# Moving the softmax-denominator gathers to ScalarE's DMA queue, and a new planned duration for GpSimd's guard

## The edit

The two gather DMAs of `norm_gather` are issued by ScalarE instead of SyncE, with the same waits, right behind the copy into `den` in ScalarE's order. In the plan, each DMA adds 0.5 us to the clock of the engine that issues it. The planned duration of the guard rises from 0.4 to 0.8 us; the instruction itself is the same.

```diff
     def q_guard(sm, F, v1):
         nb = F // 16
         return sch.add("gpsimd", (lambda g: g.tensor_scalar(
             sm[1][:, 0:nb], sm[0][:, 0:nb], 6e-12, 1.0 / UNIT, Alu.max,
-            Alu.mult)), waits=[(sDVE, v1)], inc=sPOOL, cost=0.4)
+            Alu.mult)), waits=[(sDVE, v1)], inc=sPOOL, cost=0.8)
...
             for h in range(2):
-                d = dma("sync", sDN[k],
+                d = dma("scalar", sDN[k],
                         dn[k].ap()[64 * h:64 * h + 64, 0:w],
                         den.ap()[64 * h:64 * h + 1, a:b]
                         .rearrange("o (p f) -> o p f", f=w), ws)
```

## The program it belongs to

```python
attn = softmax(where(causal, rope(q) @ rope(k).T / sqrt(64), -1e9))
x = x + (attn @ v) @ Wo + bo              # q, k, v from layernorm(x)

def fp4_quant_dequant(x):                 # blocks of 16 on the last dim
    scale = maximum(max(abs(xb)) / 6.0, 1e-12)
    idx = searchsorted(MID, abs(xb / scale))
    return GRID[idx] * sign(xb) * scale

def fp4_linear(x, w):
    return einsum(fp4_quant_dequant(x), fp4_quant_dequant(w))

h = silu(fp4_linear(z, w_gate)) * fp4_linear(z, w_up)   # z = layernorm(x)
x = x + fp4_linear(h, w_down)
```

## The kernel as it stood

| | us |
|---|---|
| median of 3 runs | 1238.89 |
| lowest, highest | 1235.24, 1327.96 |
| the profiled execution's own time | 1239.67 |
| its span, the slowest core (0) | 1238.1 |
| spans of the eight cores | 1213.1 to 1238.1 |
| busy PE, DVE, ACT, POOL | 1059.5, 1008.3, 765.2, 145.5 |

### One profiled run, no edit

One profiled execution on the slowest core, in us unless ns is written; L12 is line 12 of the kernel. 1 busy time (PEld: TensorE's weight loads), 2 busy tenths in 40 slices (PEclk: granted clock), 3 DMA queues, 4 the chain that ended last, 5 costly groups with the idle time before them and its releaser, 6 DMA issues.

```text
span 1238.1 us, 18170 instructions; the slowest of 8 cores (1213.1 to 1238.1 us)
## 1 busy us (share of the span) xinstructions
PE 1059.5 (86%) x6065; PEld 448.1 (36%) x6112; DVE 1008.3 (81%) x1067; ACT 765.2 (62%) x1000; POOL 145.5 (12%) x229
## 2 busy tenths in 40 slices
PE   1798989996698888886699479999999999999996
PEld 0343333332233222222133135444444444444443
DVE  4498998687598989898776369999999999998985
ACT  3477979894688879797756344444444444444442
POOL 1001111111111121112320000000000000000000
PEclk9899999998798989896899789999999999999998
DMA  8947676668567675578799710000000001000000
GB/s 215 258 89 169 152 180 148 159 142 126 142 162 166 135 147 126 122 175 247 164 248 253 258 49 18 35 34 28 28 33 35 35 34 35 34 35 35 17 18 34
DMA packets 110747, 139.94 MB, mean 113 GB/s; under 512 B 77536, under 2 KB 81856, under 8 KB 109760
## 3 DMA queue, kind: packets, MB, share of 16 engines
q1 hardware_dynamic: 99248, 105.09, 33.5%
q0 software_dynamic: 9680, 27.40, 10.7%
q10 hardware_dynamic: 1728, 6.29, 1.6%
HBM read 96.29 MB, written 27.13 MB: 100 GB/s over the span
## 4 chain that ended last, share of the span: by engine, by line
DVE 31%; PE 22%; issue 16%; ACT 13%; DMA 12%; POOL 3%; SPq 1%; DVEq 1%; ACTq 0%; POOLq 0%
PE ps L690 5%; PE ps L980 5%; DVE h_u L317 4%; DVE h_u L1361 4%; DMA dn<-den 4%; DVE sm_bm L300 3%; ACT PT L964 3%; PE ps L938 3%; DVE h_y L335 3%; DVE h_u L330 3%; ACT h_y L322 3%; PE ps L661 2%; PE ps L1330 2%; DVE sm_bm L312 2%; DMA x_t<-x 2%
## 5 line engine op out<-in xcount | busy, mean ns | idle before, releaser
L964 ACT ACTIVATE PT<-ps,nb 128x1024 bf16<-128x1024 f32 (+1 forms) x320 | 302.5, 1005 | 37.8 <-PE ps L945 28.7
L322 ACT ACTIVATE h_y<-h_u 128x1024 f32<-128x1024 f32 (+1 forms) x48 | 47.4, 986 | 228.8 <-DVE h_u L317 228.8
L1330 PE MATMUL ps<-wgT,xqT 128*128 128x512 bf16 (+1 forms) x768 | 170.8, 366 | 6.3 <-ACT h_u L1352 4.7
L1374 PE MATMUL ps<-wdT,hqT 128*128 128x512 bf16 x704 | 164.4, 383 | 6.3 <-ACT hqT L1303 6.3
L1330 PE MATMUL ps<-wuT,xqT 128*128 128x512 bf16 (+1 forms) x768 | 168.6, 362 | 0.0
L980 PE MATMUL ps<-PT,vat 128*64 128x512 bf16 (+3 forms) x640 | 123.1, 383 | 47.2 <-ACT PT L964 25.7
L690 PE MATMUL ps<-xlT,wqk 128*128 128x512 bf16 x481 | 123.2, 399 | 17.3 <-ACT PT L964 13.0
L938 PE MATMUL ps<-qk 64*128 64x512 bf16 (+3 forms) x640 | 115.2, 368 | 25.6 <-DVE qk L735 14.8
L980 PE MATMUL ps<-PT,ones 128*64 128x512 bf16 (+3 forms) x640 | 116.0, 364 | 0.0
L330 DVE SCALAR_TENSOR_TENSOR qx<-qy,qx 128x1024 f32<-128x1024 f32 (+1 forms) x68 | 81.0, 1191 | 28.7 <-ACT qy L322 28.5
L1330 PEld LDWEIGHTS ps<-wuT,xqT 128*128 128x128 bf16 x768 | 75.5, 98 | 78.1 <-issue 2.1
(11 more groups left out here) (91 smaller groups left out, 1538.1 us busy)
## 6 DMA issues: line engine op xcount, KB each, us to landing
qx<-wu SPq DMA_DIRECT2D x22, 512.0 KB, 4.4
qx<-wg SPq DMA_DIRECT2D x22, 512.0 KB, 5.3
x_a<-x SPq DMA_DIRECT2D x16, 512.0 KB, 16.9
qx<-wd SPq DMA_DIRECT2D x16, 512.0 KB, 4.4
x_t<-x POOLq DMA_DIRECT2D x16, 512.0 KB, 8.5
out<-x_t SPq DMA_DIRECT2D x16, 512.0 KB, 2.6
sw<-qk SPq DMA_DIRECT2D x56, 128.0 KB, 2.4
rb<-rscr POOLq DMA_DIRECT2D x28, 256.0 KB, 5.2
```

The source lines that it names most:

```text
L322: return act((lambda c: c.activation(y[:, 0:F], u[:, 0:F], AFT.Abs, scale=2.0 ** 22)), [(sDVE, v4)] + list(y_free))
L964: exp_a[n] = act((lambda c: c.activation(PT[j].ap()[:, :, o:512], sc[:, :, o:512], AFT.Exp, bias=nb12.ap(), scale=0.125)), ws, cost=0.31 + ...
L1330: ins = te.matmul(bank[:, 0:cn], xqT[t % 2].ap()[:, kc, :], w.ap()[:, n0:n1, kc, :], start=(kc == 0), stop=(kc == KC - 1))
L1374: ins = te.matmul(psO[:, nh * 512:(nh + 1) * 512], hqT[q % 2].ap()[:, jj, :], wdT.ap()[:, 4 * nh:4 * nh + 4, j, :], start=(j == 0), stop=( ...
```

## Forecast, written ahead of the run

In attention it took no engine to be full and the waiting between engines to cost the time. From 1238.9 us it took 14 for the gathers, added 5 for ScalarE's issue, took 10 for the guard: 1220 us, 1200 to 1243 in 8 of 10.

## On the chip

Change in run time: -1.3%.

The change makes the kernel faster by a little over one per cent. The median is 1222.95 us (1214.07 to 1226.23, 4 runs) against 1237.63 us for the kernel before, a ratio of 0.9874 with a 95% interval of 0.9825 to 0.9923. Ratios use fast runs alone, while medians are of all runs: in some runs of either kernel the time is some per cent longer, often with the cores of one die at a lower granted clock. Timed again later beside the kernel before, the change gave 1218.59 us, a ratio of 0.9883 (0.9805 to 0.996).

What follows compares the result with a forecast made beforehand.

Steps and rivals of the forecast that it cites:

- the main mechanism: Attention: gathers issued from ScalarE leave up to 3.7 us earlier, shortening the copy's wait and TensorE's wait for copies.
- the account of the guard: Attention, VectorE before reciprocals: a longer planned guard lets another step in; about 20 us of waits go, 10 at the end.
- The 14 us counted for the gathers: Attention: gathers issued from ScalarE gain 14 us of the 20.3 us TensorE's products waited for copies on core 0.
- Most of the long flight was that company: Gathers in attention: their long flight came mostly from standing behind SyncE's loads, stores and transposes; no separate size.
- The price on ScalarE: ScalarE in attention: issuing eleven pairs of gathers, with a wait for its own copy, takes 15.5 us, 5 on the path.
- The slow rival: Attention: ScalarE's issue starves TensorE for 15.5 us, the new order delays as much again; 1268 us, chance 0.05 (slower by over 2%).

## Looking back

### Why the prediction was right

It said 1220 us (1200 to 1243) and the measured median is 1222.95 us. The direction, the size and the main mechanism held; the account of the guard did not, and that its 10 us came out near the measured effect was luck.

**The main cause.** The gain is the end of a stall between pairs of heads: the next pair's first copy into `den` waited for the last pair's gathers, and TensorE's products waited for that copy. Most of it lay at one place. At the end of the third pair, on every core, SyncE issued the gathers 2.7 to 3.7 us after the copy, behind a transpose and a store, and the next copy waited 13.4 us on average; with the change they leave within 0.1 us and it waits 5.5 us. Over the whole of attention TensorE's wait for these copies fell from 18.1 to 7.3 us (means over the cores), and attention ended 15.5 us earlier: 11.4 us of idle time on TensorE and 4.1 us of busy time for the same products, at a granted clock of 0.944 instead of 0.926. With only that wait taken away from the kernel before, and the gathers left with SyncE, the kernel was 0.90% faster (0.45 to 1.35%) and attention ended 9.5 us earlier, while VectorE went on waiting for the same gathers. That VectorE's wait costs something too is seen there: on two cores it still held TensorE up for 16.6 us, by way of ScalarE.

**The 14 us counted for the gathers, less 5 for ScalarE's issue.** The net of 9 us was near: with the gathers moved to ScalarE, also in the plan, and the guard as before, the kernel was 0.64% faster (0.14 to 1.13%), 7.9 us of 1238.9. With the issuing queue alone changed and the order held, it was 0.29% (-0.27 to 0.85%), which holds 9 us and nothing alike. TensorE's waits for copies fell by 13.4 us on core 0 in the whole change, where 14 were counted, and by 10.8 us on average. The issue delay did go, as said: 3.7 us to 0.08 at the third pair's end.

**"Most of the long flight was that company"** on SyncE's queue is only half borne out. The longest time from issue to landing on each core, on average, fell from 16.1 to 11.7 us, and with the change's order but SyncE as issuer it was 16.1 again; yet with the guard alone, SyncE still issuing, it was 12.1. So the queue alone does not set the long flights; what does was not tried. The median stayed at 4.9 us (mean over the cores, before and after); with the issuing queue alone changed it was 5.8 us, and the longest 11.6. The Trainium skill, page "DMA: Bandwidth & Descriptors", section "Issuing engines are not separate DMA queues", says that DMAs issued by several engines run on the same 16 DMA engines and interleave, so that another issuer saves issue time only. The medians agree with it; the shorter tail is more than it would give, but since SyncE has it too with the guard alone, it need not come from the issuer.

**The price on ScalarE, 5 us on the path,** was not isolated. A pair of gathers takes 1.12 us of ScalarE's time, not the 1.41 us that SyncE took: 12 us for eleven pairs. TensorE's waits for probabilities (three kinds together, means over the cores) were 45.3 us before and 45.7 after, so no price is visible; but they were 53.0 us when the copy's wait was removed and ScalarE issued nothing, so these waits also grow when another one goes, and the two can't be told apart here. The slow rival, ScalarE starving TensorE, did not come; its 1268 us was also mis-added, as 15.5 us twice on 1238.9 make 1269.9.

**The guard is the step that failed.** It said that a longer planned guard lets the plan put another step in between and that about 20 of VectorE's 31.3 us of guard waits would go, 10 us of them at the end. The guard alone did give 0.79%, 9.8 us, but not in that way: its waits fell from 32.0 to 25.8 us alone and to 28.1 in the whole change (29.8 on the core of the 31.3). What the new order did was to put the third pair's gathers ahead of the transpose in SyncE's list, so that they left at once there too: the waits for copies fell from 18.1 to 10.9 us, and attention ended 11.1 us earlier, 4.7 us of it idle time of TensorE and 6.4 us busy time, at a granted clock of 0.946 instead of 0.926. The clock is not only the stall's doing. With the copy's wait absent from both orders, six cores had no such stall of 16.6 us; there the guard's order ended attention 2.1 us earlier with 2.6 us more idle time and 4.7 us less busy time on TensorE. The number was right by mechanisms that the prediction did not have. The guard also comes at a cost that the prediction left out: with it alone, the FFN began 82.7 us after attention instead of 78.6.

**The two parts need each other in one respect.** The order of the whole change with the gathers left to SyncE gained 0.1% (not distinguishable from nothing): the gathers of two pairs left 2.1 and 3.4 us late again, and TensorE's waits for copies rose to 20.5 us. The gathers moved with nothing else changed gained 0.3%, also within its interval. The changed order and the early issue together gave 1.26%. Which of the reordered instructions keeps the clock up stays open.

### What to carry to other kernels

When a buffer is reused as soon as a small DMA has read it, look first at the wait of the buffer's next writer and only then at the DMA's consumer: here attention ended 9.5 us earlier when only the writer's wait went, while VectorE still waited 15.4 us for the same gathers, and held TensorE up for 16.6 us on two of eight cores. A small transfer on that path must not stand behind a transfer that waits for something else: here one pair's gathers, 2.7 to 3.7 us late in a shared list, were followed by a wait of 13.4 us, and issuing them from the engine that makes their data or moving them up in the shared list both made them leave at once. What that is worth is less sure: the first alone gained 0.3%, within its interval, and the second came with a changed order that gained 0.79% in all. A planned duration in a list scheduler is a knob on the whole order, so a gain from it must be looked for in every wait and in the clock, and timed together with the other changes, since an order that gains with one issuer can gain nothing with another.

### What the runs showed of the hardware

TensorE's busy time for the same work goes with the granted clock, and the clock does not follow from the idle time in total. With the copy's wait taken away, the orders planned with the guard at 0.4 and at 0.8 had TensorE idle for 75.0 and 74.3 us in attention and yet a clock of 0.931 and 0.953, and 6.3 us less busy time at the higher one. On the six cores that had no stall of 16.6 us with the first, the second order had even 2.6 us more idle time and 4.7 us less busy time. A long stall does go with a low clock: on core 0 of the kernel before, the stretch of the 17 us stall reads

```profile
300.00:325.00 25.00, 7.79 (x37) 2.06 (x36) 9.84 (x10) 7.61 (x9) 2.60 (x5) 0.59 0.80 132
```

and after the change

```profile
300.00:325.00 25.00, 18.46 (x102) 5.69 (x98) 11.93 (x12) 15.10 (x20) 3.90 (x7) 0.84 0.86 125
```

Before, TensorE was busy for 7.79 us of the 25, at 0.59 of full speed, close to the lower of its two levels (1.2 of 2.4 GHz); after, for 18.46 us at 0.84. The Trainium skill, page "TensorE: Matmul & The Clock Gate", section "What's actually happening", says that the clock is gated to half when TensorE has been idle, which agrees with these two rows. Why the two orders above differ it does not settle here: which of the waits lower the clock was not tried.

A gather of 8 KB is also not a transfer of constant length: on core 0 of the kernel before its landing took from 2.0 to 19.6 us with the same instruction. How busy the DMA engines are does not give the length by itself: their share was 0.80 in the stretch of the longest one, and 0.86 in the same stretch after the change, where no gather of that core took over 12.6 us.
